# A three-stage attention layer: phases of four heads, with the two score passes in opposite 64-row halves of TensorE

## The diff under test

Heads are now worked in phases of four. The stacks of heads 0 to 3 of a half lie in rows 0 to 63 of `stk`, those of heads 4 to 7 in rows 64 to 127, and there are three buffers of units instead of two. In a phase the second pass works on four heads of one row half, and the first pass, five phases ahead, on four heads of the other row half, one head of each in turn. The masks of the first pass, one matmul of 128 rows before, are built from two (self) or four (cross) matmuls of 64 rows. After the four heads come the bench tasks of the phase, and after every second phase the PV of both quads of the half before. The ring of exponentials has 16 places. Score matrices for the first five tokens use all 128 rows with zeroed halves, in `qx` and `qm`; their query rows come by DMA instead of a GpSimd copy. Five idle units stand in the numbering between the cross and class stages instead of two, and the stacks of the first three class units are loaded ahead.

```diff
-    MROW = 96
+    G = 64
+    QD = HH // 2
+    MROW = CLS + 2
     KA = MROW
     KB = MROW + 3
     NM = NT * HH + 2
-    RING = 12
+    NSMALL = 10
+    NA, NB = 3, 2
+    RING = 16
     NSTORE = 16 * 6
     SCALE = float(HD) ** -0.5
     GV = 4 * 32
@@ -51,10 +55,13 @@
...
+    NBUF = 3
+    NIDLE = 5
+    OFF = B + NIDLE
...
+    LEAD = 5
+    FIRST, LAST = -12, 4 * NU + 6
+    PHASES = range(FIRST, LAST)
+
+
+    bench_at = {b: [] for b in PHASES}
+    for g in live_halves:
+        bench_at[2 * g - 3].append(("max_rows", g))
+    for g in live_halves:
+        bench_at[2 * g + 3].append(("turn_out", g))
...
+    def lead_half(b):
+
+        g = (b + LEAD) // 2
+        return g if g in chunk_base else None
+
+    def max_part(b, j):
+
+        c = max_chunks(lead_half(b))
+        n = 3 if kind(lead_half(b) // 2) == SELF else 4
+        i = n * ((b + LEAD) % 2) + j
+        return [(i, c[i])] if j < n else []
+
+    def reg_part(b):
+
+        g = lead_half(b)
+        return g is not None and kind(g // 2) == CLASS and (b + LEAD) % 2 == 1
+
+    def split_half(b):
+
+        return lead_half(b) if (b + LEAD) % 2 == 1 else None
...
+    def stacks_at(b):
+
+        t = []
+        for g in live_halves:
+            u = g // 2
+            first = kind(u) == CLASS and u < CLASS0 + NBUF
+            if b == (4 * LAST_CROSS + 8 if first else 4 * u - 7 + g % 2 if kind(u) != CLASS else 2 * g - 8):
+                t.append(g)
+        return t
...
-        stk = sb("stk", [P, 2, NH, 2, S], BF16)
-        qx = sb("qx", [P, 2, NH, 32], BF16)
-        qx_cls = sb("qx_cls", [1, 2, 2, NH, 32], BF16)
+        stk = sb("stk", [P, NBUF, 2, QD, 2, S], BF16)
+        qx = sb("qx", [P, NBUF, 2, QD, 2, 32], BF16)
+        qm = sb("qm", [P, NBUF, 2, QD, 2, 32], BF16)
+        qx_cls = sb("qx_cls", [1, 2, NBUF * 2 * QD, 32], BF16)
...
+                for r in range(2):
+                    sp.dma_start(stk[G * r:G * r + CLS, buf, g % 2],
+                                 part_scr[u].rearrange("t (d h) s q -> (t d) h s q", d=HD)[:, h0 + QD * r:h0 + QD * (r + 1)]
+                                 ).then_inc(stack_sem(g), 16)
+                    if kind(u) == CLASS:
+                        sp.dma_start(qx[G * r:G * r + CLS, buf, g % 2, :, r, 0:REG],
+                                     part_scr[u].rearrange("t (d h) s q -> (t d) h s q", d=HD)[
+                                         :, h0 + QD * r:h0 + QD * (r + 1), 0, 0:REG]).then_inc(stack_sem(g), 16)
...
-                for t in range(NT):
-                    sp.dma_start(stk[MROW:MROW + 3, buf, h0:h0 + HH, 0, P * t:P * (t + 1)],
-                                 m[:, HH * t:HH * (t + 1)]).then_inc(max_ready[g % 2], 16)
-                if kind(u) == CLASS:
-                    c = m[:, NT * HH:].rearrange("k a c -> k (a c)").rearrange("k (h r) -> k h r", h=HH)
-                    sp.dma_start(qx[MROW:MROW + 3, buf, h0:h0 + HH, :], c).then_inc(max_ready[g % 2], 16)
+                for r in range(2):
+                    at = G * r + MROW
+                    sp.dma_start(stk[at:at + 3, buf, g % 2, :, 0, :],
+                                 m[:, NT * QD * r:NT * QD * (r + 1)].rearrange("k (j t) q -> k j (t q)", t=NT)
+                                 ).then_inc(max_ready[g % 2], 16)
+                    if kind(u) == CLASS:
+                        sp.dma_start(qm[at:at + 3, buf, g % 2, :, r, :],
+                                     m[:, NT * HH + r].rearrange("k (j c) -> k j c", j=QD)
+                                     ).then_inc(max_ready[g % 2], 16)
...
             def second_pass(g, c):
 
-                u, buf, h = g // 2, (g // 2) % 2, HH * (g % 2) + c
+                u, buf, r, j = g // 2, (g // 2) % NBUF, c // QD, c % QD
                 i = HH * half_no[g] + c
+                rows = slice(G * r, G * r + KB)
                 if c == 0:
                     pe.wait_ge(max_ready[g % 2], max_count(g))
-                if i >= 2:
-                    pe.wait_ge(exp_done, i - 1)
+                if i >= NB:
+                    pe.wait_ge(exp_done, i - NB + 1)
                 at = 0
                 for t, a, b in SPANS[kind(u)]:
-                    last = pe.matmul(ps_b[:, i % 2, at:at + b - a], stk[0:KB, buf, h, 1, t * P:(t + 1) * P],
-                                     stk[0:KB, buf, h, 0, a:b], start=True, stop=True)
+                    last = pe.matmul(ps_b[:, i % NB, at:at + b - a], stk[rows, buf, g % 2, j, 1, t * P:(t + 1) * P],
+                                     stk[rows, buf, g % 2, j, 0, a:b], start=True, stop=True)
                     at += b - a
                 last.then_inc(scores, 1)
 
             def first_pass(g, i, chunk):
 
                 what, h1 = chunk
-                u, buf, h0 = g // 2, (g // 2) % 2, HH * (g % 2)
+                u, buf, r = g // 2, (g // 2) % NBUF, h1 // QD
+                rows = slice(G * r, G * r + KA)
                 no = chunk_base[g] + i
                 if i == 0:
                     pe.wait_ge(stack_sem(g), stack_count(g))
-                if what == "reg":
-                    pe.wait_ge(qx_ready, class_no(g) + 1)
-                if no >= 3:
-                    pe.wait_ge(max_taken, no - 2)
-                bank = ps_a[:, no % 3, :]
+                if no >= NA:
+                    pe.wait_ge(max_taken, no - NA + 1)
+                bank = ps_a[:, no % NA, :]
 
                 def part(dst, h, t, a, b, start):
-                    return pe.matmul(dst, stk[0:KA, buf, h, 0, t * P:(t + 1) * P], stk[0:KA, buf, h, 1, a:b],
+                    return pe.matmul(dst, stk[rows, buf, g % 2, h % QD, 0, t * P:(t + 1) * P],
+                                     stk[rows, buf, g % 2, h % QD, 1, a:b],
                                      start=start, stop=True, skip_group_check=True)
 
+                half = slice(G * r, G * r + G)
+
+                def mask(at, step, n, e, t):
+                    v = bank[:, at:at + step * (n - 1) + G] if n == 1 else bank.rearrange(
+                        "p (a k) -> p a k", k=step)[:, 0:n, at:at + G]
+                    m = pick[half, 4 * P + G * t:4 * P + G * (t + 1)]
+                    pe.matmul(v, pick[half, P * e:P * (e + 1)], m if n == 1 else m.unsqueeze(1).broadcast_to([G, n, G]),
+                              start=first[0], stop=False, skip_group_check=True)
+                    first[0] = False
+
+                first = [True]
                 if what == "tile0":
-                    pe.matmul(bank, identb[:, :], mask_c[:, :, :].rearrange("p a b -> p (a b)"),
-                              start=True, stop=False, skip_group_check=True)
+                    mask(0, P, 4, 0, 0)
+                    mask(G, P, 4, 1, 0)
                     for j in range(4):
-                        last = part(bank[:, P * j:P * (j + 1)], h0 + h1 + j, 0, 0, P, False)
+                        last = part(bank[:, P * j:P * (j + 1)], h1 + j, 0, 0, P, False)
                 elif what == "tile1":
-                    pe.matmul(bank.rearrange("p (a b) -> p a b", a=2)[:, :, P:S], identb[:, :], mask_c[:, 0:2, :],
-                              start=True, stop=False, skip_group_check=True)
+                    mask(P, S, 2, 0, 0)
+                    mask(P + G, S, 2, 1, 0)
                     for j in range(2):
-                        last = part(bank[:, S * j:S * (j + 1)], h0 + h1 + j, 1, 0, S, False)
+                        last = part(bank[:, S * j:S * (j + 1)], h1 + j, 1, 0, S, False)
                 elif what == "window":
-                    pe.matmul(bank[:, 0:2 * WW], identb[:, :], mask_w[:, :, :].rearrange("p a b -> p (a b)"),
-                              start=True, stop=False, skip_group_check=True)
+
+                    mask(2 * G, 0, 1, 1, 0)
+                    mask(G, S, 2, 0, 0)
+                    mask(WW, 0, 1, 2, 1)
+                    mask(0, S, 2, 3, 1)
                     for t in range(NT):
                         a = t * (S - WW)
-                        last = part(bank[:, WW * t:WW * (t + 1)], h0 + h1, t, a, a + WW, False)
+                        last = part(bank[:, WW * t:WW * (t + 1)], h1, t, a, a + WW, False)
                 elif what == "full":
                     for t in range(NT):
-                        last = part(bank[:, S * t:S * (t + 1)], h0 + h1, t, 0, S, True)
+                        last = part(bank[:, S * t:S * (t + 1)], h1, t, 0, S, True)
                 else:
-                    for j in range(4):
-                        for q in range(2):
-                            last = pe.matmul(bank[32 * j:32 * j + 32, S * q:S * (q + 1)],
-                                             qx[0:KA, buf, h0 + 4 * q + j, :], stk[0:KA, buf, h0 + 4 * q + j, 1, :],
+                    for q in range(2):
+                        for j in range(QD):
+                            last = pe.matmul(bank[32 * j:32 * j + 32, S * q:S * (q + 1)], qx[:, buf, g % 2, j, q, :],
+                                             stk[:, buf, g % 2, j, 1, :],
```

(158 more changed lines are left out.)

302 lines of the change are left out of this document (146 added, 156 removed).

## The program it belongs to

```python
x = x + _L0_attn_ref(_layernorm(x), ...)            # causal
x = x + _L0_xattn_ref(_layernorm(x), ctx_1024, ...) # |i - j| <= 64
x = x + _L0_ffn_ref(_layernorm(x), ...)             # by class
# in each: q, k, v are split into 16 heads of 8
scores = jnp.einsum('bhqd,bhkd->bhqk', q, k) / jnp.sqrt(jnp.float32(HEAD_DIM))
attn = jax.nn.softmax(jnp.where(mask, scores, -jnp.inf), axis=-1)
ctx = jnp.einsum('bhqk,bhkd->bhqd', attn, v)
# class stage: the class comes from the cosine of q with a global vector,
# scaled by its smallest and largest value over all tokens
sim = (sim - sim.min()) / (sim.max() - sim.min())
pos = sim > 0.9
```

## The kernel as it stood

| | before |
|---|---|
| median of 3 runs | 532.7 us (529.59 to 534.08) |
| span of the profiled execution | 529.1 us |
| TensorE matmul busy | 433.9 us (82%) |
| TensorE weight load busy | 296.0 us (56%) |
| VectorE busy | 377.0 us (71%) |
| ScalarE busy | 290.0 us (55%) |
| GpSimd busy | 172.4 us (33%) |

### Its profile

The page is one execution under the profiler, slowest core; times in us unless marked ns, Lnnn a source line. Parts: engine busy times, 40 slices in busy tenths (PEclk is TensorE's granted clock), DMA queues, the critical chain, the costliest instruction groups (busy, mean ns, idle before and its releaser), DMA issues.

```text
span 529.1 us, 13604 instructions
## 1 busy us (share of the span) xinstructions
PE 433.9 (82%) x4921; PEld 296.0 (56%) x4921; DVE 377.0 (71%) x971; ACT 290.0 (55%) x659; POOL 172.4 (33%) x331
## 2 busy tenths in 40 slices
PE   5367989998998888888888886525499998999996
PEld 3145656665665656666656664311266665766653
DVE  3366788777786798898898884376367776877842
ACT  2104756766665647656665565320166665766773
POOL 8702364223332454564555456210101010010100
PEclk9988999999999999999999999755669999999998
DMA  3584335442453334553455421502113231323100
GB/s 104 157 170 115 68 91 123 105 115 61 96 124 93 67 91 99 127 140 98 105 135 128 93 62 35 120 0 64 34 39 65 48 76 37 78 45 77 38 24 13
DMA packets 56278, 44.41 MB, mean 84 GB/s; under 512 B 10018, under 2 KB 53396, under 8 KB 53908
## 3 DMA queue, kind: packets, MB, share of 16 engines
q1 hardware_dynamic: 56212, 43.54, 35.7%
HBM read 22.96 MB, written 20.55 MB: 82 GB/s over the span
## 4 chain that ended last, share of the span: by engine, by line
PE 42%; DMA 19%; issue 12%; DVE 11%; POOL 8%; ACT 5%; SPq 3%; ACTq 0%; POOLq 0%; DVEq 0%
PE ps_v L612 9%; DMA stk<-part_scr 8%; PE ps_b L547 8%; PE ps_a L566 7%; POOL pr L1099 6%; DMA stk<-cls_scr 5%; DMA max_scr<-mt 4%; DVE nm L896 3%; PE bench L667 2%; PE bench L700 2%; ACT pr L838 2%; PE bench L668 2%; PE bench L639 1%; SPq L459 1%; PE ps_a L580 1%
## 5 line engine op out<-in xcount | busy, mean ns | idle before, releaser
L896 DVE TENSOR_REDUCE nm<-ps_a 128x2 f32<-128x512 f32 (+2 forms) x368 | 222.2, 637 | 59.5 <-PE ps_a L566 58.4
L838 ACT ACTIVATE pr<-ps_b 128x384 f32<-128x384 f32 (+1 forms) x384 | 196.2, 528 | 79.3 <-PE ps_b L547 75.9
L566 PE MATMUL ps_a<-stk 96*128 96x256 bf16 (+2 forms) x768 | 135.0, 267 | 8.1 <-DMA stk<-cls_scr 8.0
L547 PE MATMUL ps_b<-stk 99*128 99x256 bf16 (+2 forms) x768 | 134.8, 259 | 4.8 <-ACT pr L838 4.4
L612 PE MATMUL ps_v<-pr,vv 128*32 128x256 f32 (+2 forms) x1536 | 89.5, 351 | 8.6 <-POOL pr L1099 7.9
L566 PEld LDWEIGHTS ps_a<-stk 96*128 96x128 bf16 x768 | 73.7, 102 | 34.3 <-DMA stk<-cls_scr 12.1
L1099 POOL TENSOR_SCALAR_AFFINE_SELECT pr<-pr 128x256 f32<-128x256 f32 (+1 forms) x128 | 65.0, 538 | 50.0 <-ACT pr L838 49.9
L547 PEld LDWEIGHTS ps_b<-stk 99*128 99x128 bf16 x768 | 64.1, 99 | 26.5 <-ACT pr L838 11.7
L612 PEld LDWEIGHTS ps_v<-pr,vv 128*32 128x32 f32 x1536 | 41.5, 110 | 37.7 <-POOL pr L1099 11.5
L1093 POOL TENSOR_SCALAR_AFFINE_SELECT pr<-pr 128x1024 f32<-128x1024 f32 x32 | 35.1, 1098 | 83.8 <-ACT pr L838 83.8
L777 ACT ACTIVATE mt<-bench 48x128 bf16<-48x128 bf16 (+1 forms) x48 | 12.9, 269 | 65.0 <-PE bench L639 64.9
(11 more groups left out here) (141 smaller groups left out, 537.6 us busy)
## 6 DMA issues: line engine op xcount, KB each, us to landing
stk<-part_scr SPq DMA_DIRECT2D x48, 384.0 KB
part_scr<-parts SPq DMA_DIRECT2D x48, 192.0 KB, 3.1
part_scr<-parts SPq DMA_DIRECT2D x48, 128.0 KB, 2.4
part_scr<-parts SPq DMA_DIRECT2D x48, 64.0 KB, 2.0
stk<-max_scr SPq DMA_DIRECT2D x96, 6.0 KB
out_dram<-xr SPq DMA_DIRECT2D x8, 128.0 KB, 3.7
xr<-in_x_dram SPq DMA_DIRECT2D x1, 896.0 KB, 5.7
max_scr<-mt SPq DMA_DIRECT2D x32, 12.0 KB
```

The lines of the kernel that those rows point to most:

```text
L547: last = pe.matmul(ps_b[:, i % 2, at:at + b - a], stk[0:KB, buf, h, 1, t * P:(t + 1) * P], stk[0:KB, buf, h, 0, a:b], start=True, stop=True)
L566: return pe.matmul(dst, stk[0:KA, buf, h, 0, t * P:(t + 1) * P], stk[0:KA, buf, h, 1, a:b], start=start, stop=True, skip_group_check=True)
L838: act.activation(pr[:, i % RING, 0:wd], ps_b[:, i % 2, 0:wd], ACT.Exp, scale=SCALE).then_inc(exp_done, 1)
L896: dve.tensor_reduce(dst, src, AX.X, ALU.max, negate=True).then_inc(max_taken, 1)
```

## Expected

Score matmuls on TensorE were taken to bound the class stage, with VectorE the next limit. The sum was 532.7 - 15 (class) - 10 (cross) - 11 (self) + 2 (longer lead), about 499 us, range 474 to 527.

## Measured

Run time went up by 10.3%.

The changed kernel takes 584.93 us (582.59 to 589.49, 4 runs) against 531.76 us for the kernel before: a ratio of 1.103, with a 95% interval of 1.096 to 1.110. It is slower by 53 us, where 499 us was forecast. Times of the runs further down are medians of the executions within 1.5% of the same kernel's fastest, and four profiles (of the later loading, of both runs with PV spread and fillers, and of half rows in the old order) are of slower ones.

What follows compares the result with a forecast made beforehand.

Steps and rivals of the forecast that it cites:

- The two passes can run side by side: Score matmuls on TensorE, class stage: overlap removes up to 1.76 us from a half and leaves about 7.6 us.
- About half of the gain is lost to waits: Class stage: few score banks and grouped TensorE work leave 8.4 us a half, about 15 us off over 16 halves.
- The base: Class stage before the change: a half was taken to come round every 9.33 us.
- the wait for GpSimd's masks goes: Cross stage: PV comes half a batch later and stops waiting for masks, 0.6 us a half, 10 us in all.
- the self stage 11 us: Self stage: gains as in the class stage, but with masks also overlapping, about 0.7 us a half, 11 us.
- The longer lead: Start, and between cross and class stages: first passes lead by five phases instead of four, adding about 2 us.
- The strongest way to the other side: Row halves do not overlap; waits of some 0.25 us in each of 48 halves, about 545 us; slower given 0.13.

Runs made afterwards that it cites:

- the later loading: The changed kernel with only the first class unit's stacks and class rows handled around the forming of the classes, the second and third later: 584.5 us, 1.106.
- both runs with PV spread and fillers: The changed kernel with added identity matmuls and PV spread over the phase: 609.6 us, 1.142; the same with bench tasks spread too: 645.5 us, 1.204.

## Afterwards

### Why the prediction was wrong

**The main cause.** Score matmuls on half the rows made TensorE run at its lower clock for long stretches, which cost 66 us, and overlapping them returned only 41; the new order of the work cost another 29. These three measured parts add up to the 53 us by which the kernel became slower. Each is taken from the time above the kernel before as it ran beside the run, and is known to within some 3 to 7 us.

- The new order, with all that came with it but the half rows, costs 29 us. With every score and mask matmul on all 128 rows of the array, so that nothing overlaps, the kernel took 558.1 us against 529.3 us.
- Half rows cost 66 us more. With both passes in the same row half, so that a score matmul uses 50 to 53 rows and none can overlap, it took 623.2 us against 528.8 us.
- The overlap returns 41 us. With the two passes in opposite row halves, as the change has it, the kernel took 584.9 us against 531.8 us.

So the half rows with their overlap cost 24 us net. That the 66 us are a loss of clock is shown in the class stage, where 48 of them lie (198.8 us with half rows, 150.4 with full rows). In the new order, score matmuls of 50 to 53 rows run for long stretches at the lower of the two clock levels (0.5 of full speed, 1.2 GHz), also while TensorE is busy nearly all the time: it was 38.6 of 40 us busy at a mean clock of 0.62, and with 128-row matmuls 36.4 of 40 us busy at 1.00. At full clock a half of the class stage (eight heads) took about the same in both, 9.8 and 9.7 us; at 0.62 it took 13.6 to 13.9 us. The values differ too, since scores over all rows are sums over two heads; but the kernel before, where 48 of 96 rows held zeros, or partly so, kept the clock as well. The Trainium skill, page "TensorE: Matmul & The Clock Gate", says in Part 1 that the clock is set by how busy the array has recently been. These two rows go the wrong way round for that if busy is read as the profile's busy time, and the measurement decides. How the rows in use come to set the clock the runs do not show, and they are not all of it: with half rows in the old order the clock was full up to 360 us, shortly before the end of the cross stage, and again in the later part of the class stage.

Point by point:

- *"The two passes can run side by side, and that removes up to 1.76 us of TensorE from a half and leaves about 7.6 us."* Right: matmuls of the two row halves start 10 ns apart, and at full clock TensorE was busy for 7.65 us of a class half. The Trainium skill, page "TensorEngine Tiling (Array Packing)", Key Properties, says that tiles execute in parallel, and the trace agrees.
- *"About half of the gain is lost to waits: 8.4 us a half in the class stage, 15 us off."* The step that failed, in two ways. First, the term for the waits was too small: some 0.8 us a half was allowed, and 1.83 us of 9.48 us were idle. TensorE issued the score matmuls of two heads, waited 0.47 us for an exponential, issued those of a third, and waited again. So even at full clock a half took 9.5 us and not 8.4, and without the overlap 9.8 us: the overlap gave 0.35 us. Second, the sum took every duration at full clock, because the stretch before ran at 1.00, and did not ask whether the clock would stay there: halves in which it fell took 11.4 to 12.0 us. The class stage went from 142.7 to 164.6 us. With 128-row matmuls in the same order it took 150.4 us: 14 of the 22 us come with the half rows, 8 with the order. The base was mis-sized as well: a half was 9.33 us by two marks, but it alternates, and the mean over two was 8.7 us.
- *"In the cross stage the wait for GpSimd's masks goes, 10 us; the self stage 11 us."* Self and cross together took 297.0 us in the new order with full rows, as long as the 296.6 us before; with half rows and overlap they grew to 308.3 us. The wait did go, but it was 7.9 us of 25.0 us of waits of TensorE in the cross stage. Waits for exponentials (11.9 us) and for VectorE (9.8 and 5.6 us) took its place and made 27.8 us of waits in all, and 25.8 us in the new order with full rows. The forecast subtracted a wait and did not ask which one would end next. Whether grouping the bench tasks (projections and transposes) behind each phase makes these waits stays open: with these tasks and PV spread over the phase, and with added 128-row matmuls to hold the clock, four units took 20.3 us each at full clock, against 23.4 us with only PV spread and the added matmuls, where the clock was lower; but that kernel as a whole took 645.5 us.
- *"The longer lead costs about 2 us."* Mis-sized tenfold: the first exponential came 8.1 us later, and the stretch between the cross and class stages grew by 12.8 us. Both stay with full rows (6.9 and 13.2 us), so they belong to the order. The 24 stack transfers in that stretch are not the cause, since with 8 in their place it still took 54.05 us, against 54.6 us. The chain of waits there shows two rounds of normalization and query projection between the last copy and the combining of the cosine limits (357.15 to 380.69 us; 337.35 to 353.94 us before) and one more phase of first passes ahead of the first second pass; that was read, not tried. What delays the start was not tried.
- *"The strongest way to the other side: the halves do not overlap, 545 us."* They did overlap. Had they not, the time would have been about 623 us, because the clock falls further; the rival missed the clock too.

The first theories after the result fell as well. That the batch of PV matmuls was the cost was wrong: spread out, it cost 30 us more. Added 128-row matmuls held the clock at 1.00 through the middle of the class stage, and yet the kernel took 591.0 us: that stage as a whole took 164.9 us, as long as without them, and self and cross grew by 7 us. The one part of the change tried in the old order settles that the rows are a cost by themselves: the kernel before with 50 and 53 rows instead of 96 and 99, and the same work, took 590.4 instead of 529.3 us. There the larger part was not the clock but the switch between half-row and 128-row matmuls, some 0.10 us each time; self and cross grew by 37 us, 35 of them at full clock.

### What to carry to other kernels

Before packing two small matmuls into the row halves of the array, check what granted clock the stretch has and price it at both levels: with 128 rows in use, zeros among them, this kernel kept the full clock, and with half of them in runs of score matmuls it did not. Count the switches too, since here a matmul of another tile shape between the packed ones cost 0.20 us. And when a wait is taken off, ask which one ends next: TensorE's busy time fell here as forecast, and the waits that came up were larger than what it saved. A period is read over two rounds at least, since a single pair of marks can catch the longer of two that alternate.

### What the runs showed of the hardware

- The granted clock depends on more than TensorE's busy time: 0.62 with matmuls of 50 to 53 rows at 38.6 of 40 us busy, 1.00 with 128-row matmuls at 36.4 of 40 us. In the old order with half rows it stayed at 0.50 from the start of the class stage until about 480 us, with TensorE 40.00 of 40 us busy from 440 us on; with 96 and 99 rows it was back at 0.96 in the stretch from 390 to 410 us.
- At full clock, a 128-row matmul behind half-row matmuls starts about 0.10 us later than behind 96- or 99-row matmuls, and so do half-row matmuls behind a 128-row one (0.27 us from start to start in place of 0.16 to 0.18). The Trainium skill, page "TensorEngine Tiling (Array Packing)", Key Properties, says that a change of the tiling mode drains the engine. The rows agree with that, and give the size.
- Rows of zeros were not free to leave out: without 46 of them, with the same work in the same order, the kernel took 590.4 us in place of 529.3 us.
